# The second feed-forward as a pipeline over groups, with reconstruction weights in blocks of 128 rows

### Which function is being tuned?

```python
# x: the layer-normed input (64, 64, 128); E = 8 experts, D = DO = 128, R = 64, H = 32
base = jnp.einsum('btd,do->bto', x, W_base) + b_base
h = jax.nn.relu(jnp.einsum('btd,edh->ebth', x, Wd1) + bd1[:, None, None, :])
recon = jnp.einsum('ebth,ehd->ebtd', h, Wd2) + bd2[:, None, None, :]
losses = jnp.mean((recon - x[None]) ** 2, axis=(2, 3))
idx = jnp.argmin(losses, axis=0)
a = jax.nn.relu(jnp.einsum('btd,bdr->btr', x, Wa_down[idx]) + ba_down[idx][:, None, :])
adapter_out = jnp.einsum('btr,bro->bto', a, Wa_up[idx]) + ba_up[idx][:, None, :]
return base + adapter_out
# then: x = x + tanh(g_ffn[1]) * that, and the next layer norms x
```

### What does the change do?

- The groups become a software pipeline, unrolled: iteration i has the reconstructions of group i, between them the choice, masking, up projection and residual of group i-1 and the norm of group i-2, and the encoders of group i+1. Two iterations behind the last group finish tail and norm.
- The reconstruction weights are copied once into `d2`, a block of 128 rows for each expert in which all but its 32 rows are zero, and a reconstruction is a matmul of 128 rows with the whole half of `h1`.
- `diff`, `sq` and the reconstruction banks are three deep in place of two, `sums` and `a` are double, encoders and down projections share two banks, the masked `a` is written in place, and the norm turns through `misc` and the residual through a bank of its own (`turn`).

In the diff below the removed `group` functions of each engine are left out (they stand in the kernel before).

```diff
--- before.py
+++ after.py
@@ -1800,34 +1800,44 @@
     w_d2 = core.w("l1_d2").rearrange("p (c d) -> p c d", c=2)
     w_up = core.w("l1_up").rearrange("p (c d) -> p c d", c=4)
     bd1, bd2, bdn, bup = core.col("l1_bd1"), core.col("l1_bd2"), core.col("l1_bdn"), core.col("l1_bup")
+    place = {}
+    for c in range(2):
+        place["h1", 0, c] = len(place)
+    for g in range(GROUPS):
+        for kind, u, c in (("a", g, 0), ("a", g, 1), ("h1", g + 1, 0), ("a", g, 2), ("a", g, 3), ("h1", g + 1, 1)):
+            if u < GROUPS:
+                place[kind, u, c] = len(place)
     with ExitStack() as ctx:
         sb = lambda name, shape, dt=F32: core.sb(ctx, "l1f_" + name, shape, dt)
         ps = lambda name, shape=(P, 512), dt=F32: core.ps(ctx, "l1f_" + name, shape, dt)
         sem = core.counters(3)
         ones = sb("ones", [P, P])
+        d2 = sb("d2", [P, E, D])
         h1 = sb("h1", [P, 2, GT])
-        diff = sb("diff", [P, 2, GT])
-        sq = sb("sq", [P, 2, GT])
-        sums = sb("sums", [P, E, B])
+        diff = sb("diff", [P, 3, GT])
+        sq = sb("sq", [P, 3, GT])
+        sums = sb("sums", [P, 2, E, B])
         loss = sb("loss", [P, B, E])
         m = sb("m", [P, B])
         eq = sb("eq", [P, B, E])
         oh = sb("oh", [P, B, E])
         mask = sb("mask", [P, 4, B])
         bias = sb("bias", [P, 2, B])
-        a = sb("a", [P, 4, GT])
-        am = sb("am", [P, 4, GT])
+        a = sb("a", [P, 2, 4, GT])
         yT = sb("yT", [P, GT])
-        ph = [ps(f"ph{i}") for i in range(2)]
-        pr = [ps(f"pr{i}") for i in range(2)]
-        pa = [ps(f"pa{i}") for i in range(2)]
-        acc, misc = ps("acc"), ps("misc")
+        down = [ps(f"down{i}") for i in range(2)]
+        recon = [ps(f"recon{i}") for i in range(3)]
+        acc, turn, misc = ps("acc"), ps("turn"), ps("misc")
         ns = NormSems(sem)
-        ones_ready, h1_done, h1_ready, recon_done = sem("ones_ready"), sem("h1_done"), sem("h1_ready"), sem("recon_done")
+        ones_ready, d2_zero, d2_ready, km_zero = sem("ones_ready"), sem("d2_zero"), sem("d2_ready"), sem("km_zero")
+        down_done, down_copied, recon_done = sem("down_done"), sem("down_copied"), sem("recon_done")
...
             @block.gpsimd
             def _(pool):
                 nc.gpsimd.memset(ones[:, :], 1.0).then_inc(ones_ready, 1)
+                nc.gpsimd.memset(d2[:, :, :], 0.0).then_inc(d2_zero, 1)
+                pool.wait_ge(core.w_loaded[3], 16)
+                pool.wait_ge(d2_zero, count(1))
+                for e in range(E):
+                    r, c = slice(H * (e % 4), H * (e % 4 + 1)), e // 4
+                    nc.gpsimd.tensor_copy(d2[r, e, :], w_d2[r, c, :]).then_inc(d2_ready, 1)
+                pool.wait_ge(d2_ready, count(E))
                 nc.gpsimd.memset(km[:, :, :, :, :], 0.0).then_inc(km_zero, 1)
                 pool.wait_ge(km_zero, count(1))
 
...
+                def mask_down(g):
                     pool.wait_ge(mask_ready, count(g * 2 + 2))
...
                     for c in range(4):
...
+                        pool.wait_ge(down_copied, count(place["a", g, c] + 1))
+                        t = by_block(a[:, g % 2, c, :])
+                        nc.gpsimd.tensor_tensor(t, t, bcast(mask[:, c, :], 2, SEQ), ALU.mult).then_inc(am_ready, 1)
+
+                for i in range(GROUPS + 2):
+                    if live(i - 2):
+                        norm_gpsimd(core, nc, pool, ns, i - 2)
+                    if live(i - 1):
+                        mask_down(i - 1)
 
...
             def _(pe):
                 pe.wait_ge(core.w_loaded[3], 16)
                 pe.wait_ge(ones_ready, count(1))
...
+                def x_of(g):
+                    return core.xnT[:, g * GT:(g + 1) * GT]
+
+                def encode(g, c):
+                    n = place["h1", g, c]
+                    after(pe, down_copied, n - 1)
+                    nc.tensor.matmul(down[n % 2][:, :], w_d1[:, c * P:(c + 1) * P], x_of(g), start=True, stop=True)\
+                        .then_inc(down_done, 1)
+
+                def adapt_down(g, c):
+                    n = place["a", g, c]
+                    after(pe, down_copied, n - 1)
+                    nc.tensor.matmul(down[n % 2][:, :], w_dn[:, c * P:(c + 1) * P], x_of(g), start=True, stop=True)\
+                        .then_inc(down_done, 1)
+
+                def reconstruct(g, e):
+                    n = g * E + e
+                    if e % 4 == 0:
+                        pe.wait_ge(down_copied, count(place["h1", g, e // 4] + 1))
+                    after(pe, diff_done, n - 2)
+                    nc.tensor.matmul(recon[n % 3][:, :], d2[:, e, :], h1[:, e // 4, :], start=True, stop=True)\
+                        .then_inc(recon_done, 1)
+
+                def losses(g):
+                    pe.wait_ge(red_done, count((g + 1) * E))
+                    after(pe, ns.ready, g - 1)
+                    nc.tensor.matmul(misc[:, 0:E * B], ones[:, :], sums[:, g % 2, :, :].rearrange("p e b -> p (e b)"),
                                      start=True, stop=True).then_inc(loss_done, 1)
...
+
+                def base(g):
+                    after(pe, y_ready, g)
+                    nc.tensor.matmul(acc[:, :], w_base, x_of(g), start=True, stop=False)
+
+                def adapt_up(g, chunks):
+                    for c in chunks:
+                        pe.wait_ge(am_ready, count(g * 4 + c + 1))
+                        ins = nc.tensor.matmul(acc[:, :], w_up[:, c, :], a[:, g % 2, c, :], start=False, stop=(c == 3))
+                    if c == 3:
+                        ins.then_inc(acc_done, 1)
+
+                def turn_norm(g):
+                    if live(g + 1):
+                        pe.wait_ge(chain, count((g + 1) * 8 + 1))
                     after(pe, ns.ready, g)
...
+                    norm_tensor(core, nc, pe, ns, g, misc)
+
+                def turn_y(g):
                     pe.wait_ge(y_ready, count(g + 1))
...
+                    after(pe, res_done, g)
+                    residual_tensor(core, nc, pe, yT, turn, y_turned)
+
+                encode(0, 0)
+                encode(0, 1)
+                pe.wait_ge(d2_ready, count(E))
+                for i in range(GROUPS + 2):
+                    if live(i):
+                        reconstruct(i, 0)
+                        reconstruct(i, 1)
+                    if live(i - 1):
+                        losses(i - 1)
+                    if live(i):
+                        reconstruct(i, 2)
+                        adapt_down(i, 0)
+                        reconstruct(i, 3)
+                    if live(i - 1):
+                        base(i - 1)
+                    if live(i):
+                        adapt_down(i, 1)
+                        reconstruct(i, 4)
+                    if live(i - 1):
+                        adapt_up(i - 1, range(0, 2))
+                    if live(i):
+                        reconstruct(i, 5)
+                    if live(i - 1):
+                        adapt_up(i - 1, range(2, 4))
+                    if live(i + 1):
+                        encode(i + 1, 0)
+                    if live(i):
+                        reconstruct(i, 6)
+                        adapt_down(i, 2)
+                    if live(i - 2):
+                        turn_norm(i - 2)
+                    if live(i):
+                        reconstruct(i, 7)
+                    if live(i - 1):
+                        turn_y(i - 1)
+                    if live(i):
+                        adapt_down(i, 3)
+                    if live(i + 1):
+                        encode(i + 1, 1)
 
...
+                def copy_encoded(g, c):
+                    n = place["h1", g, c]
+                    act.wait_ge(down_done, count(n + 1))
+                    if g > 0:
+                        act.wait_ge(recon_done, count((g - 1) * E + 4 * (c + 1)))
+                    nc.scalar.activation(h1[:, c, :], down[n % 2][:, :], ACT.Relu, bias=bd1[:, c:c + 1])\
+                        .then_inc(down_copied, 1)
+
+                def copy_down(g, c):
+                    n = place["a", g, c]
+                    act.wait_ge(down_done, count(n + 1))
+                    after(act, acc_done, g - 1)
+                    nc.scalar.activation(a[:, g % 2, c, :], down[n % 2][:, :], ACT.Relu, bias=bdn[:, c:c + 1])\
+                        .then_inc(down_copied, 1)
+
+                def square(g, e):
+                    n = g * E + e
+                    act.wait_ge(diff_done, count(n + 1))
+                    after(act, red_done, n - 2)
+                    nc.scalar.activation(sq[:, n % 3, :], diff[:, n % 3, :], ACT.Square).then_inc(sq_done, 1)
+
+                copy_encoded(0, 0)
+                copy_encoded(0, 1)
+                for i in range(GROUPS + 2):
+                    if live(i):
+                        square(i, 0)
+                        square(i, 1)
+                        square(i, 2)
```

(115 more changed lines are left out.)

### Where does the old version spend its time?

One profiled execution on the slowest core, in us unless ns is written; L12 is line 12 of the kernel. 1 busy time (PEld: TensorE's weight loads), 2 busy tenths in 40 slices (PEclk: granted clock), 3 DMA queues, 4 the chain that ended last, 5 costly groups with the idle time before them and its releaser, 6 DMA issues. The chain is left out here.

```text
span 2538.8 us, 39617 instructions
## 1 busy us (share of the span) xinstructions
PE 2175.7 (86%) x12508; PEld 1171.5 (46%) x12531; DVE 1663.6 (66%) x3418; ACT 887.5 (35%) x1559; POOL 614.0 (24%) x826
## 2 busy tenths in 40 slices
PE   3759899999989799999999788779969999949965
PEld 2634444444444356666666322235544444425531
DVE  4857776777677567777777555547755665536668
ACT  4522201211221066666666333313332222213335
POOL 4631111110011145555554212122210000022201
PEclk8569999999999899999999788779989999979985
DMA  3303221321223311111111000000000000010001
GB/s 97 141 1 68 52 59 25 67 51 28 56 52 67 107 32 34 34 33 33 33 33 35 1 0 0 0 9 12 11 8 1 0 0 0 0 25 13 12 4 33
DMA packets 116404, 80.31 MB, mean 32 GB/s; under 512 B 92777, under 2 KB 111081, under 8 KB 111812
## 3 DMA queue, kind: packets, MB, share of 16 engines
q1 hardware_dynamic: 116292, 78.91, 12.9%
HBM read 55.08 MB, written 2.82 MB: 23 GB/s over the span
## 5 line engine op out<-in xcount | busy, mean ns | idle before, releaser
L1021 PE MATMUL l0f_acc<-l0f_z,w_all 128*128 128x512 f32 x512 | 235.4, 623 | 22.8 <-DVE l0f_z L1245 22.8
L913 POOL TENSOR_TENSOR l0f_v<-l0f_val,l0f_top 64x256 f32<-64x256 f32 x128 | 78.2, 611 | 522.2 <-DVE l0f_val L1205 514.7
L967 PE MATMUL l0f_work<-w_all,l0f_xs 128*128 128x512 f32 x384 | 190.0, 619 | 9.3 <-DVE l0f_val L1200 8.0
L1021 PEld LDWEIGHTS l0f_acc<-l0f_z,w_all 128*128 128x128 f32 x512 | 101.7, 200 | 156.1 <-issue 129.5
L2170 PE MATMUL a_score<-keys_by_head,a_qT 128*64 128x512 f32 x512 | 146.8, 656 | 10.0 <-DMA keys_by_head<-w_all 9.3
L2672 DVE TENSOR_TENSOR l2f_work<-l2f_work,l2f_pu 128x512 f32<-128x512 f32 x104 | 71.5, 688 | 120.4 <-ACT l2f_work L2583 118.8
L1205 DVE COPY_PREDICATED l0f_val<-l0f_oh,l0f_work 128x512 f32<-128x512 int32 x160 | 116.9, 731 | 48.8 <-PE l0f_work L967 31.6
L241 POOL TENSOR_SCALAR var_eps<-mean_var 128x4 f32<-128x4 f32 (+1 forms) x64 | 14.6, 227 | 532.6 <-DVE mean_var L225 530.7
L2583 ACT ACTIVATE l2f_work<-l2f_pg 128x512 f32<-128x512 f32 x104 | 62.1, 597 | 207.1 <-PE l2f_pc L2523 174.7
L2528 PE MATMUL l2f_acc<-l2f_work,w_all 128*128 128x512 f32 x208 | 107.8, 600 | 13.0 <-DVE l2f_work L2676 11.7
L1705 DVE TENSOR_REDUCE l1x_ms_k<-l1x_sq_k 128x8 f32<-128x512 f32 x64 | 43.9, 685 | 102.2 <-ACT l1x_sq_k L1591 102.2
(11 more groups left out here) (370 smaller groups left out, 4857.8 us busy)
## 6 DMA issues: line engine op xcount, KB each, us to landing
l0f_first_mask<-onehots SPq DMA_DIRECT2D x32, 512.0 KB, 5.8
w_all<-onehots SPq DMA_DIRECT2D x32, 512.0 KB, 11.8
l1x_v<-l1x_vr SPq DMA_DIRECT2D x256, 64.0 KB, 2.1
w_all<-in_weights SPq DMA_DIRECT2D x1, 4640.0 KB, 17.1
l0x_m_b<-running_max SPq DMA_DIRECT2D x16, 256.0 KB, 4.5
keys_by_head<-w_all SPq DMA_DIRECT2D x256, 8.0 KB
keys_by_head<-ctxT_all SPq DMA_DIRECT2D x256, 8.0 KB
w_all<-in_weights SPq DMA_DIRECT2D x1, 2500.5 KB, 9.9
```

Source lines behind the costliest of these rows:

```text
L913: nc.gpsimd.tensor_tensor(v2[a * SEQ:(a + 1) * SEQ, t % 2, b, :, a, :], val[r, t % 2, :, :].rearrange("p (c a) k -> p c a k", a=2)[:, :, a ...
L967: nc.tensor.matmul(value_banks[e % 3][:, :], xs[:, t * P:(t + 1) * P], ve[:, e, :], start=True, stop=True).then_inc(ve_done, 1)
L1021: nc.tensor.matmul(acc[:, :], oe[:, n % E, n // E, :], z[:, n % Z, :], start=(n == 0), stop=(n == C * E - 1)).then_inc(acc_done, 1)
```

### How fast was the old version?

| what | value |
|---|---|
| median of 3 runs | 2544.79 us (2542.79 to 2733.52) |
| the profiled execution: its time / its span | 2540.59 us / 2538.8 us |
| busy over the span: PE, DVE, ACT, POOL | 86%, 66%, 35%, 24% |
| TensorE's granted clock, mean | 0.905 |
| stage at 1420 to 1648 us: PE, DVE, ACT, POOL busy | 188.90, 132.25, 73.80, 42.12 us of 228 |
| its granted clock | 0.78 |
| loss matmul, first to last of 8 groups | 1431.5 to 1633.7 us, 28.9 us a group |

### Faster or slower?

The kernel now needs 2.9% less time.

The kernel after takes 2467.61 us (median of four runs, 2463.77 to 2469.17) where before took 2543.79 us: about 76 us less, and a ratio of 0.971 (95% interval 0.9697 to 0.9723). One of the four executions of before was a slow one of 2733.52 us; the ratio leaves it out, and without it the median of before is 2542.79 us. The profiled execution took 2468.33 us, 72.3 us less than that of before.

What follows compares the result with a forecast made beforehand. TensorE's 18 us of work plus 1.5 to 2 us of waiting were taken to give 20 us a group. Seven periods save 62 us, net about 60 us with the ends: 2484 us, range 2468 to 2510.

Steps and rivals of the forecast that it cites:

- The cause of the slow clock: TensorE in the reconstructions: matmuls of 32 rows drop its clock to 0.50; blocks of 128 rows should end that.
- The rival by which the kernel would have ended near 2585 us: TensorE's clock not lifted by the blocks: 38 records at 0.83 us, 32 us a group plus transposes; no separate chance given.
- The period: One pipelined group: TensorE's 18 us of work plus its wait at the loss matmul, 20 us where before took 28.9 us.
- the wait at the loss matmul: TensorE stands about 1.5 to 2 us a group for the last difference and sum, behind the next group's first difference.
- the ends of the pipeline: First group saves some 14 us; last group's lone tail and norm cost about 15 us, building blocks some 2 us.
- Which engine sets the period: Work in a pipelined group: TensorE 18 us, VectorE 17.1 us, with TensorE also waiting at the loss matmul.
- The 2 us for the blocks: At the kernel's start: building the blocks of 128 rows delays it by some 2 us.

### Why was the prediction right in direction and some 16 us too cautious?

**The outcome and its main cause.** The kernel went from 2543.79 to 2467.61 us because a group of the second feed-forward went from 28.9 to 18.5 us: seven periods of 10.4 us less are 72.9 us, against 72.3 us between the two profiled executions. It takes both parts of the change. With the blocks of 128 rows alone the kernel took 2532.91 us (26.9 us a group, 0.25% less than before). With the pipeline alone, its reconstructions of 32 rows, it took 2511.49 us (24.5 us a group, 1.1% less). Together they give 2.9%, more than twice the 1.3% of the two added up; a group is 10.4 us shorter, where 1.9 and 4.4 us add up to 6.3 us. (The percentages are ratios to runs of before made beside each kernel.) The pipeline takes the waits out from between TensorE's matmuls, so that TensorE's time becomes nearly the whole group's time; then the clock at which TensorE runs counts in full. The blocks save 6.1 us a group inside the pipeline and 1.9 us outside it. Of the 6.1 us the clock is some 4 us by an estimate (a mean of 0.83 is a third of 24.5 us at half speed); the rest goes to the joins between 32-row and full-row matmuls.

**The cause of the slow clock: right.** The prediction laid the fall of TensorE's clock (0.50 in the reconstructions, 1.00 around the encoders) on the matmuls of 32 rows and expected blocks of 128 rows to end it. With the blocks alone, in the old order with its waits, the clock over the stage rose from 0.79 to 0.96, and in the kernel after it is 1.00. With 32-row matmuls in the new order it is 0.83, though TensorE was busy 158.97 of 171 us. Nor was it the change between the two shapes: in the kernel before the eight 32-row reconstructions of a group run one behind the other, and the clock in them was 0.50. The rival by which the kernel would have ended near 2585 us, a clock that the blocks do not lift, did not occur. The Trainium skill, "TensorE: Matmul & The Clock Gate", section "What's actually happening", describes two rates of the array, 1.2 and 2.4 GHz, and says that the array starts at the lower one and that activity releases it. The trace agrees on the two levels: 0.50 and 1.00 of full speed. That section lays the rate on how busy the engine is; here TensorE's mean clock was 0.83 while it was busy 158.97 of 171 us with 8 of a group's 19 large matmuls on 32 rows, and 0.96 while it was busy only 149.00 of 189 us with all of them on 128 rows. The measurement decides: in this kernel the rows made the difference.

**The period: right in kind, mis-sized.** The prediction summed 18 us of TensorE's work and 1.5 to 2 us of waiting at the loss matmul to 20 us a group. Measured are 17.6 to 17.8 us of work and 0.89 us of waiting, 18.5 to 18.7 us. This is the step that failed: the wait was taken at about twice its size, and the sum was rounded up. The prediction had the old group's last difference and sum behind the new group's first difference; only the sum stands there. The first difference and that sum are 1.4 us, but TensorE spends part of this on the next group's second reconstruction, so that only 0.89 us show. Seven periods at 1.5 us less are 11 us of the 16 us by which 2484 us was too high; the ends of the pipeline, below, are another 4 us. The measured 2467.61 us lies 0.4 us under the range's lower end of 2468 us.

**Which engine sets the period: left half open, now settled.** VectorE (17.1 us) and TensorE (18 us) stood close together in the sum. With the base projection left out, 0.86 us a group for TensorE alone, the period fell from 18.5 to 17.7 us. With VectorE's product and sum for the bias left out, 1.1 us a group, it stayed at 18.4 us, and the wait at the loss matmul at 0.89 us. TensorE's work sets the period; the wait on top of it is for VectorE, and whether shortening VectorE's work right before it would help was not tried.

**The ends of the pipeline: right in kind, too dear.** The pipeline's first group has no tail to carry, and its last has nothing to hide its tail behind. The prediction took 14 us saved in the first group against 15 us of lone tail and 2 us of building blocks, a net loss of 3 us. Measured from the first encoder to the first loss matmul the stage gained 2.3 us, and from the last loss matmul to the end of the norm it lost 0.9 us: a net gain of 1.4 us, where the forecast had a loss of 3 us. The 2 us for the blocks were hardly seen. TensorE waited 0.20 us for them, because GpSimd built them while the encoders ran.

### What carries over to other kernels?

Look at the granted clock of each stretch before costing an overlap. In this kernel TensorE set the pace once the waits were gone, and matmuls of 32 rows, which cost 1.9 us a group behind waits, then cost 6.1 us, by an estimate 4 us of it through the clock. A matmul over few contraction rows can be made one over all 128 with a zero-padded weight: here it took no longer at full clock (0.86 us to the next start), and it lifted the mean clock from 0.83 to 1.00. To find the pace-setter among engines that are both over 90% busy, take one instruction off each in turn and read the period, not the total. Where the instruction stood matters: one taken from a stretch with slack says nothing of a stretch without.

### What did the runs show of the hardware?

VectorE's small product for the bias grew fourfold once it ran beside GpSimd. Its row by tile before (ns min/median/max, first and last start):

```profile
L1951 DVE TENSOR_TENSOR l1f_eq<-l1f_oh,cols x8: 224/226/226, 1433.9 to 1636.1; 128x64 f32<-128x64 f32 x8
```

And after, with two lines of the drain's timeline:

```profile
L2046 DVE TENSOR_TENSOR l1f_eq<-l1f_oh,cols x8: 226/909/965, 1434.7 to 1561.9; 128x64 f32<-128x64 f32 x8
...
1561.94 4.08 POOL L1865 TENSOR_TENSOR l1f_a<-l1f_a,l1f_mask 128x512 f32<-128x512 f32 x4 [1.58 <-DVE l1f_mask L2042]
...
1562.96 3.40 DVE L233 TENSOR_SCALAR xn<-x_all,mean_var,rstd 128x128 f32<-128x128 f32 x4
```

Before, the product had just run when GpSimd's masking began (1433.89 and 1434.12 us in the first group), and took 226 ns. After, it meets a running mask instruction (1042 ns each) and takes 909 ns: one that began at 1471.96 us was over at 1472.87 us, as the mask's second instruction was (1470.75 us and twice 1.04 us). In the drain four norm instructions of VectorE (128x128 each) took 3.40 us beside the mask, and 1.11 us at 1574.95 us with GpSimd idle. VectorE's difference, which reads one operand from PSUM, kept its 0.74 us beside the same mask instructions. The Trainium skill, "SBUF — State Buffer", section "SBUF: two separate sides", tells of a port pair that VectorE's instructions with two SBUF inputs, or in a two-port mode, share with GpSimd, and that the first comer holds for its whole instruction. The 909 ns for the product with its two SBUF inputs agree. What slowed the norm's instructions was not tried. The longer product did not set the period: with the product and the sum behind it left out, a group took the same 18.4 to 18.5 us.

A 32-row matmul placed between full-row ones is not cheaper than a full one, even at full clock: 1.05 us to the next start against 0.86 us, and 0.95 us in place of 0.86 us for the matmul ahead of it. What makes these joins dearer was not tried.
